# Splitting the group statistics of the first stage between VectorE and ScalarE, and building the convolution mixing matrices from one product per output position

## The chip, the core and the metric

The kernel runs on one core of a Trainium2 chip. All data are float32. The metric is the device time of one execution in microseconds (us): the median of several executions, lower is better.

## The reference, cut to what matters

The input `x` has the shape (4, 96, 256, 256). Two layers follow each other, each a residual block behind a group normalisation.

```python
def _gn(v, G=32, eps=1e-5):
    B_, C_, H_, W_ = v.shape
    g = v.reshape(B_, G, C_ // G, H_, W_)
    m = jnp.mean(g, axis=(2, 3, 4), keepdims=True)
    s = jnp.var(g, axis=(2, 3, 4), keepdims=True)
    return ((g - m) / jnp.sqrt(s + eps)).reshape(v.shape)
...
x = x + _L0_conv_ref(_gn(x), ...)   # window attention over the 3 most similar 8x8 windows, plus a 3x3 depthwise conv in each window
x = x + _L1_conv_ref(_gn(x), ...)   # projections, 3x3 conv, a scan in two directions, normalisation, gate
```

What matters here is at the very beginning. The first layer needs, for each image and group of three channels, the mean and variance of the whole image; for each 8x8 window the maximum of each channel (`dsx = x.reshape(B, C, gh, GS, gw, GS).max(axis=(3, 5))`), from which similar windows are chosen; and the 3x3 depthwise convolution inside windows of 64 positions (`lepe_w`, 9 taps a channel), which the kernel applies as one 64x64 mixing matrix for each channel.

## The kernel before, in words

The program (`program`, near the end of the file) runs stages one after another; each ends with a barrier of all engines (L84), so nothing of a later stage overlaps an earlier one. In order: `setup_weights`, `image_stats`, `group_coefficients` ("g0"), `top_windows`, `window_convs`, `attend`, `group_coefficients` ("g1"), `project_in`, `image_convs`, `scan_pass` twice, `norm_gate_out`.

`setup_weights` loads sixteen small tensors from SP's queue (L116). The last of them, `w_lepe`, copies the 864 convolution taps to all 128 partitions. VectorE (L125) and TensorE (L135) wait until all sixteen have landed; a short chain of products follows.

`image_stats` is the stage that is changed. It does two jobs that have nothing to do with each other.

- The statistics. The image data are read in 128 row tiles, each of 96 channels (partitions) by 2,048 columns (8 rows of 256), 768 KB. SP issues a tile's load (L205) into one of 4 slots of `a_x` once VectorE has freed it. VectorE then runs four `bn_stats` of 512 columns each (L214) and one maximum over the 8x8 windows, a `tensor_reduce` over all 2,048 columns (L217), and frees the slot. VectorE is the only reader of `a_x`.
- The mixing matrices `wconv`, 96 channels by a 128x128 matrix with one 64x64 block for each of two windows. For each group of 4 channels and each of 9 taps ScalarE writes four scaled identities (L174, 128x128 each, scale read from `w_lepe`) and TensorE multiplies them with a shift matrix and adds up over the taps in PSUM (L194, 128x512); after 9 taps ScalarE copies the group to `wconv` (L180). That is 864 scalings, 216 products (each recorded as two matmuls), 24 copies. The shift matrices, 128 x 9 x 128, are loaded by SP ahead of the first tile (L200).

The core of the VectorE loop:

```python
for q in range(RT // 512):
    nc.vector.bn_stats(stats[...], xin[:, s, q * 512:(q + 1) * 512])
nc.vector.tensor_reduce(pooled[...], xin[:, s, :].rearrange("c (r w k) -> c w r k", r=GS, k=GS),
                        AX.XY, ALU.max).then_inc(x_free, 1)
```

`group_coefficients` aggregates the statistics of each of the 4 images (`bn_aggr`, L239, 768 numbers each), turns mean and variance into mean and mean square, averages over the three channels of a group with one product (L270), and takes the reciprocal root through a chain of small VectorE steps (L247 to L265) and one ScalarE `Sqrt` (L276). It is used again, as "g1", before the second layer.

Of the kernel before, what the change touches and what calls it, by code (L numbers as in the profile page):

```python
# [19 lines left out]
RT = GS * W  # L20
PAIRS = GW // 2
TOPK = 3
L = H * W
# [63 lines left out]
def setup_weights(core, w):  # L87

    nc, d = core.nc, core.d
    with core.stage() as k:  # L90
# [16 lines left out]
            (w["group"][:], d["group"]), (w["centre"][:], d["centre"]), (w["mean"][:], d["mean"]),  # L107
            (w["inw"][:], d["in_w_t"]), (w["wo"][:], d["wo_t"]),
            (w["onwb"][:], d["onwb"]), (w["scale"][:], d["scale_w"]),
            (w["lepe"][:], d["lepe_w"].partition_broadcast(128)),  # L110
        ]
        with nc.Block() as block:
            @block.sync
# [28 lines left out]
                mm(p2[0:1, 0:C], bsum[:], w["wp1"][0:C, :]).then_inc(folded, 1)  # L142


def image_stats(core, w, stats, pooled, wconv):

    nc, d = core.nc, core.d  # L150
    x = d["x"].rearrange("b c (g r) w -> c b g (r w)", r=GS)
    CG = 4
    SLOTS = 4
    with core.stage() as k:
        xin = k.sb("a_x", [C, SLOTS, RT])
        x_in = [k.sem(f"a_x_in{s}") for s in range(SLOTS)]
        x_free = k.sem("a_x_free")
        shifts = k.sb("a_shifts", [128, 9, 128])
        taps = k.sb("a_taps", [128, 2, CG, 128])
        pw = [k.ps(f"a_pw{i}", [128, CG * 128]) for i in range(2)]  # L160
        shifts_in, scaled, multiplied, copied = (k.sem("a_" + n) for n in ("shifts_in", "scaled", "multiplied",
                                                                        "copied"))
        with nc.Block() as block:
            @block.scalar
            def _(act):
                act.sem_inc(copied, 2)
                with act.Fori(0, C // (2 * CG)) as i:
                    for g in range(2):
                        for t in range(9):
                            n = g * 9 + t  # L170
# [8 lines left out]
                        act.wait_ge(multiplied, i * 18 + (g * 9 + 11))  # L179
                        nc.scalar.copy(wconv[:, bass.ds(i * (2 * CG * 128) + g * CG * 128, CG * 128)], pw[g][:]  # L180
                                       ).then_inc(copied, 1)

            @block.tensor
            def _(pe):
                pe.sem_inc(multiplied, 2)
                pe.wait_ge(shifts_in, 16)
                with pe.Fori(0, C // (2 * CG)) as i:
                    for g in range(2):

                        pe.wait_ge(copied, i * 2 + (g + 1))  # L190
                        for t in range(9):
                            n = g * 9 + t
                            pe.wait_ge(scaled, i * 18 + (n + 1))
                            nc.tensor.matmul(pw[g][:], shifts[:, 8 - t, :],  # L194
                                             taps[:, n % 2, :, :].rearrange("p c m -> p (c m)"),
                                             start=(t == 0), stop=(t == 8)).then_inc(multiplied, 1)

            @block.sync
            def _(sp):
                sp.dma_start(shifts[:], d["shifts"]).then_inc(shifts_in, 16)  # L200
                with sp.Fori(0, B) as b:
                    with sp.Fori(0, GH // SLOTS) as g:
                        for s in range(SLOTS):
                            sp.wait_ge(x_free, b * GH + g * SLOTS + (s + 1))
                            sp.dma_start(xin[:, s, :], x[:, b, g * SLOTS + s, :]).then_inc(x_in[s], 16)  # L205

            @block.vector
            def _(dve):
                dve.sem_inc(x_free, SLOTS)
                with dve.Fori(0, NT // SLOTS) as g:  # L210
                    for s in range(SLOTS):
                        dve.wait_ge(x_in[s], g * 16 + 16)
                        for q in range(RT // 512):
                            nc.vector.bn_stats(  # L214
                                stats[:, bass.ds(g * (SLOTS * 24) + (s * 24 + q * 6), 6)],
                                xin[:, s, q * 512:(q + 1) * 512])
                        nc.vector.tensor_reduce(  # L217
                            pooled[:, bass.ds(g * (SLOTS * GW) + s * GW, GW)],
                            xin[:, s, :].rearrange("c (r w k) -> c w r k", r=GS, k=GS),
                            AX.XY, ALU.max).then_inc(x_free, 1)  # L220


def group_coefficients(core, w, name, stats, gscale, gbias):

    nc = core.nc
    with core.stage() as k:
# [6 lines left out]
        step, grouped, rooted = k.sem(name + "step"), k.sem(name + "grouped"), k.sem(name + "rooted")  # L233
        per = NT // B * 24
        with nc.Block() as block:
            @block.vector
            def _(dve):
# [5 lines left out]
                nc.vector.tensor_copy(s2[:, 0, :], mv[:, :, 0]).then_inc(step, 1)  # L243
# [23 lines left out]
            @block.tensor  # L267
            def _(pe):
                pe.wait_ge(step, 3)
                nc.tensor.matmul(pg[:, 0:2 * B], w["group"][:], s2[:].rearrange("c a b -> c (a b)"),  # L270
                                 start=True, stop=True).then_inc(grouped, 1)

# [1547 lines left out]
def program(nc, dram, upto=99):  # L1820
    with ExitStack() as ctx:
# [6 lines left out]
        nbr_w = core.sb("nbr_w", [128, NW // 128, TOPK])  # L1828
        nbr_i = core.sb("nbr_i", [128, NW // 128, TOPK], U32)
        with ExitStack() as early:  # L1830
            w["lepe"] = early.enter_context(nc.sbuf_tensor("w_lepe", [128, C * 9], F32))
            setup_weights(core, w)
            wconv = early.enter_context(nc.sbuf_tensor("wconv", [128, C * 128], F32))
            with ExitStack() as pool:
                stats = pool.enter_context(nc.sbuf_tensor("stats", [C, NT * 24], F32))
                pooled = pool.enter_context(nc.sbuf_tensor("pooled", [C, NW], F32))
                image_stats(core, w, stats, pooled, wconv)
                group_coefficients(core, w, "g0", stats, gscale, gbias)
# [61 lines left out]
def arrays(i):  # L1900
# [9 lines left out]
        wp=f(a["L0_conv_Wp"]), bp=f(a["L0_conv_bp"].reshape(1, C)), lepe_w=f(a["L0_conv_lepe_w"].reshape(C * 9)),  # L1910
# [24 lines left out]
```

## Time and profile before

| what | value |
|---|---|
| median of 3 executions | 10,865.41 us |
| all three | 10,865.84, 10,865.41, 10,850.80 us |
| the profiled execution | 10,854.96 us, of which the span of the trace is 10,853.2 us |
| TensorE busy | 9,240.9 us (85%) |
| VectorE busy | 6,901.5 us (64%) |
| ScalarE busy | 5,893.1 us (54%) |
| GpSimd busy | 3,286.6 us (30%) |
| mean granted TensorE clock | 0.91 |

The shares are means over stages with quite different limits. The stage `image_stats` takes the stretch from about 17 us to about 610 us of the span. DMA share in the windows view is the busy share of the 16 DMA engines (1.00 is all of them), GB/s what they moved, PEclk the granted TensorE clock (1.00 is the upper level, 0.50 the lower).

### The profile page before, as it was taken

The numbers are of one execution on the slowest core, as the hardware profiler recorded it, in microseconds if no ns is written. First come the engines' busy times: TensorE is split into PE (matmuls) and PEld (weight loads), VectorE is DVE, ScalarE is ACT, GpSimd is POOL, SyncE is SP. The second block draws the span as 40 slices with busy tenths as digits, with TensorE's granted clock in tenths as the row PEclk, the third lists the DMA queues.
The fourth block names the chain that finished last, engine by engine and source line by source line (L and its number), as shares of the span: only waits on it lengthen the run. The fifth ranks groups of instructions, "written<-read, shape, count | busy, mean of one in ns | idle before, by whom it ended". The sixth has DMA issues, their size and how long they took to land. (4 is left out here: it accounts for less than half of the span.)

```text
span 10853.2 us, 144998 instructions
## 1 busy us (share of the span) xinstructions
PE 9240.9 (85%) x45698; PEld 4897.3 (45%) x45698; DVE 6901.5 (64%) x7457; ACT 5893.1 (54%) x7578; POOL 3286.6 (30%) x2004
## 2 busy tenths in 40 slices
PE   7357888888688888888899968699998999899999
PEld 2024666666577777777533323233332333333333
DVE  9996343434566666666533323299998999755555
ACT  7324444444455555555333323388886777655555
POOL 0000000000233333332000010077776777644444
PEclk8678787878799999989999989899999999999999
DMA  6613666665777777777699999845556777799999
GB/s 170 171 35 87 169 177 171 174 174 158 224 240 238 249 243 246 236 249 238 197 337 333 326 225 311 252 170 177 176 174 221 264 265 264 228 290 277 277 277 275
DMA packets 995022, 2432.58 MB, mean 224 GB/s; under 512 B 461186, under 2 KB 660898, under 8 KB 834978
## 3 DMA queue, kind: packets, MB, share of 16 engines
q1 hardware_dynamic: 525986, 1919.91, 57.5%
q0 software_dynamic: 73472, 407.44, 11.5%
q10 hardware_dynamic: 395264, 100.67, 4.2%
q8 instruction: 256, 4.19, 0.2%
q14 instruction: 44, 0.36, 0.0%
HBM read 1519.41 MB, written 908.33 MB: 224 GB/s over the span
## 5 line engine op out<-in xcount | busy, mean ns | idle before, releaser
L1606 POOL TENSOR_TENSOR s_db<-s_dl,s_ui 128x1024 f32<-128x1024 f32 x384 | 909.8, 2369 | 825.3 <-DVE s_dl L1644 825.3
L1600 POOL TENSOR_TENSOR s_acc<-s_yt,s_acc 128x1024 f32<-128x1024 f32 x384 | 908.3, 2365 | 503.0 <-DVE s_yt L1639 257.8
L1633 DVE TENSOR_TENSOR_SCAN s_hs<-s_da,s_hs,s_p_b 128x1024 f32<-128x1024 f32 x384 | 901.0, 2346 | 39.9
L1814 POOL TENSOR_TENSOR o_gt<-o_tn,o_zi 96x1024 f32<-96x1024 f32 x256 | 601.9, 2351 | 840.9 <-DVE o_tn L1797 840.9
L1494 PE MATMUL s_p_c<-s_xd,s_pick 128*128 128x512 f32 x1536 | 753.4, 613 | 16.1
L1494 PE MATMUL s_p_d<-s_xd,s_wdt 128*128 128x512 f32 x1536 | 736.6, 602 | 7.5 <-DVE s_dl L1644 5.8
L783 PE MATMUL d_p_o<-d_at,d_vt 128*96 128x128 f32 x4096 | 563.8, 297 | 192.9 <-DVE d_pr L943 178.2
L1144 DVE TENSOR_SCALAR p_xo<-p_px,p_bcur 96x1024 f32<-96x1024 f32 x256 | 327.7, 1280 | 577.8 <-PE p_pz L1114 566.4
L1795 DVE TENSOR_TENSOR o_tn<-o_p_y,o_rs 96x1024 f32<-96x1024 f32 x256 | 312.5, 1221 | 583.4 <-ACT o_rs L1771 583.4
L1330 PE MATMUL v_pc<-v_xi,v_band 64*64 64x512 f32 x4608 | 522.8, 604 | 163.7 <-issue 108.6
L515 PE MATMUL l_pt<-w_ident,l_xn 96*128 96x96 f32 x2048 | 388.1, 366 | 293.1 <-ACT l_xt L404 236.7
L915 DVE SCALAR_TENSOR_TENSOR d_mix<-d_near,nbr_w,d_mix 128x1536 f32<-128x1536 f32 x256 | 486.4, 1900 | 221.7 <-DMA d_near<-mid_xg,d_idx 183.0
L783 PEld LDWEIGHTS d_p_o<-d_at,d_vt 128*96 128x96 f32 x4096 | 523.3, 182 | 222.2 <-issue 206.6
L749 PEld LDWEIGHTS d_p_v<-w_wvp,d_cx 96*128 96x128 f32 x4096 | 542.1, 199 | 177.8 <-issue 137.8
L1159 ACT ACTIVATE p_zo<-p_pz,p_bcur 96x1024 f32<-96x1024 f32 x256 | 283.8, 1110 | 623.2 <-DMA mid_zs<-p_zo 383.9
L489 POOL DMA_DIRECT2D mid_part<-l_xr x128 | 64.9, 507 | 1737.5 <-DVE l_xr L478 1549.9
L749 PE MATMUL d_p_v<-w_wvp,d_cx 96*128 96x96 f32 x4096 | 565.7, 283 | 29.4 <-ACT d_vt L865 29.3
L1004 POOL TENSOR_TENSOR d_ex<-d_ex,d_rs 128x512 f32<-128x512 f32 x256 | 291.4, 1138 | 982.7 <-DVE d_rs L956 981.0
L729 PE MATMUL d_p_t<-d_xw,d_gcur 96*97 96x512 f32 x1024 | 522.6, 635 | 75.2 <-issue 71.4
L478 DVE TENSOR_TENSOR l_xr<-l_pw,l_xr 96x512 f32<-96x512 f32 x512 | 351.7, 687 | 363.7 <-PE l_pw L500 363.7
L860 ACT ACTIVATE d_tq<-d_p_t,d_gbcur 97x1024 f32<-97x1024 f32 x256 | 285.3, 1114 | 502.5 <-PE d_p_t L729 499.9
L978 POOL DMA_INDIRECT d_near<-mid_xg,d_idx x384 | 465.4, 1212 | 272.4 <-POOL d_idx L966 98.3
(176 smaller groups left out, 20018.1 us busy)
## 6 DMA issues: line engine op xcount, KB each, us to landing
s_ui<-mid_u SPq DMA_DIRECT2D x384, 512.0 KB, 4.2
a_x<-in_x SPq DMA_DIRECT2D x128, 768.0 KB, 5.2
l_xr<-in_x SPq DMA_DIRECT2D x128, 768.0 KB, 7.4
mid_xg<-l_xn ACTq DMA_DIRECT2D x128, 768.0 KB, 7.3
mid_part<-l_xr POOLq DMA_DIRECT2D x128, 768.0 KB, 7.1
d_pr<-mid_part SPq DMA_DIRECT2D x128, 768.0 KB, 5.5
d_xw<-in_x SPq DMA_DIRECT2D x128, 768.0 KB, 5.3
mid_x<-d_pr SPq DMA_DIRECT2D x128, 768.0 KB, 4.5
```

The lines of the kernel that those rows point to most:

```text
L515: mm = nc.tensor.transpose(pt[g % 2][:, i * C:(i + 1) * C], xn[:, g // GPR % NS, 2 * pair:2 * pair + 2, :].rearrange("c n s -> c (n s)"), ...
L729: mm = nc.tensor.matmul(p_t[:, h * 512:(h + 1) * 512], gcur[:, (side + k // BODY) % 2, :], row[:, lo:lo + 8], start=True, stop=True)
L749: mm = nc.tensor.matmul(p_v[:, j * C:(j + 1) * C], windows(k, lo, lo + 2, side)[0:C].rearrange("c n s -> c (n s)"), w["wvp"][:], start=Tru ...
L783: mm = nc.tensor.matmul(p_o[:, 2 * j:2 * j + 2, :, :].rearrange("c n r k -> c (n r k)"), vt[:, k % 2, j, :], at[:, k % 2, 2 * j:2 * j + 2, ...
L915: nc.vector.scalar_tensor_tensor(quarter(h), near_in[:, piece(h, j), :], nbr_w[:, t, j:j + 1], quarter(h), ALU.mult, ALU.add).then_inc(sum ...
L978: pool.indirect_dma_start(near_in[:, piece(h, j), :], None, near[:], bass.IndirectOffsetOnAxis(idx[:, h % 2, j:j + 1], 0)).then_inc(got[pi ...
L1330: mm = nc.tensor.matmul(pc[j % 2 * GROUPS + 2 * t + r][64 * h:64 * h + 64], band[lines, j % 2, dx, :], xi[lines, j % SLOTS, t, 2 * h:2 * h ...
L1494: mm = nc.tensor.matmul(to[:, h * MM:(h + 1) * MM], lhs[rows, h, :], xd[rows, s % 2, :], start=True, stop=True)
L1600: nc.gpsimd.tensor_tensor(to, yt[:, g, :], to, ALU.add).then_inc(added, 1)
L1606: nc.gpsimd.tensor_tensor(db[:, m, :], dl[:, m, :], ui[:, ss, gg, :], ALU.mult).then_inc(gained, 1)
L1633: nc.vector.tensor_tensor_scan(hs[:, m % 4, r], da[:, m % 2, r], p_b[:, r], hs[:, (m + 1) % 4, last:last + 1], ALU.mult, ALU.add).then_inc ...
L1814: nc.gpsimd.tensor_tensor(gt[:, kk % 4, :], tn[:, kk % 2, :], zi[:, slot(kk), half(kk)], ALU.mult).then_inc(gated, 1)
```

## The change

1. `image_stats` gives ScalarE a part of the statistics. Of each tile's 2,048 columns VectorE takes the first 704 in two `bn_stats` of 352 columns, and still the window maximum over all 2,048. ScalarE takes the other 1,344: one `Copy` with `accum_out` (their sum) and one `Square` with `accum_out` (the sum of squares), their outputs thrown away in two alternating `spill` buffers. SP refills a slot once both VectorE (`x_seen`) and ScalarE (`x_summed`) are through with it.
2. The mixing matrices are built otherwise: for each of the 128 output positions one product of a 9x128 shift matrix with the 9x96 taps gives all 96 channels at once. Four positions share a PSUM tile, and ScalarE copies it to `wconv` (384 columns, written 128 floats apart) behind its two passes, one in each of the last 32 tiles. The 864 scalings, the 216 products and the 24 copies of before go.
3. The shift matrices have nine partitions now, 64 KB each; they and the taps (9x96) are loaded behind the fifth row tile instead of ahead of the first. The copy of the taps to 128 partitions in `setup_weights` goes.
4. The loops of the stage are written out, where they were hardware loops.
5. `group_coefficients` takes the sums: 384 numbers for each `bn_aggr` of "g0", one reduce over the sums, a scaling of the `bn_stats` part by 704/2048, and one step that adds the two parts. For "g1" it does what it did, with one more semaphore.

The diff, cut to its core:

```diff
+    shifts = np.ascontiguousarray(shifts.transpose(1, 0, 2)[::-1])
...
-            (w["lepe"][:], d["lepe_w"].partition_broadcast(128)),
...
+BY_DVE = 704
+def image_stats(core, w, stats, pooled, sums, wconv):
     SLOTS = 4
+    CHUNK = BY_DVE // 2
+    POS = 4
...
+        shifts = k.sb("a_shifts", [9, 128, 128])
+        lepe = k.sb("a_lepe", [9, C])
+        spill = k.sb("a_spill", [C, 2, 2, RT - BY_DVE])
+        pw = [k.ps(f"a_pw{i}", [128, 512]) for i in range(2)]
...
             @block.scalar
             def _(act):
                 act.sem_inc(copied, 2)
-                        for t in range(9):
-                            act.wait_ge(multiplied, i * 18 + (n + 1))
-                            for c in range(CG):
-                                ins = nc.scalar.activation(
-                                    taps[:, n % 2, c, :], w["ident"][:], ACT.Copy,
-                                    scale=w["lepe"][:, bass.ds(i * (2 * CG * 9) + ((g * CG + c) * 9 + t), 1)])
-                            ins.then_inc(scaled, 1)
...
+                def keep(g):
+                    act.wait_ge(multiplied, g + 1)
+                    nc.scalar.copy(wconv[:].rearrange("p (c m) -> p m c", m=128)[:, g * POS:(g + 1) * POS, :],
+                                   pw[g % 2][:, 0:POS * C].rearrange("p (m c) -> p m c", m=POS)).then_inc(copied, 1)
+                for t in range(NT):
+                    act.wait_ge(x_in[t % SLOTS], t // SLOTS * 16 + 16)
+                    part = xin[:, t % SLOTS, BY_DVE:]
+                    if t >= 2:
+                        act.wait_ge(x_summed, t - 1)
+                    nc.scalar.activation(spill[:, t % 2, 0, :], part, ACT.Copy, accum_out=sums[:, 0, t:t + 1])
+                    nc.scalar.activation(spill[:, t % 2, 1, :], part, ACT.Square, accum_out=sums[:, 1, t:t + 1]
+                                         ).then_inc(x_summed, 1)
+                    if t >= NT - 128 // POS:
+                        keep(t - (NT - 128 // POS))
             @block.tensor
             def _(pe):
+                pe.wait_ge(consts, 32)
+                for g in range(128 // POS):
+                    pe.wait_ge(copied, g + 1)
+                    for i in range(POS):
+                        mm = nc.tensor.matmul(pw[g % 2][:, i * C:(i + 1) * C], shifts[:, g * POS + i, :], lepe[:],
+                                              start=True, stop=True)
+                    mm.then_inc(multiplied, 1)
             @block.sync
             def _(sp):
-                sp.dma_start(shifts[:], d["shifts"]).then_inc(shifts_in, 16)
+                for t in range(NT):
+                    if t >= SLOTS:
+                        sp.wait_ge(x_seen, t - SLOTS + 1)
+                        sp.wait_ge(x_summed, t - SLOTS + 1)
+                    sp.dma_start(xin[:, t % SLOTS, :], x[:, t // GH, t % GH, :]).then_inc(x_in[t % SLOTS], 16)
+                    if t == SLOTS:
+                        sp.dma_start(lepe[:], d["lepe_w"]).then_inc(consts, 16)
+                        sp.dma_start(shifts[:], d["shifts"]).then_inc(consts, 16)
             @block.vector
             def _(dve):
+                for t in range(NT):
+                    s = t % SLOTS
+                    dve.wait_ge(x_in[s], t // SLOTS * 16 + 16)
+                    for q in range(2):
+                        nc.vector.bn_stats(stats[:, t * 12 + q * 6:t * 12 + q * 6 + 6],
+                                           xin[:, s, q * CHUNK:(q + 1) * CHUNK])
+                    nc.vector.tensor_reduce(
+                        pooled[:, t * GW:(t + 1) * GW],
+                        xin[:, s, :].rearrange("c (r w k) -> c w r k", r=GS, k=GS), AX.XY, ALU.max).then_inc(x_seen, 1)
...
+def group_coefficients(core, w, name, stats, gscale, gbias, sums=None):
+                if sums is not None:
+                    nc.vector.tensor_reduce(more[:], sums[:].rearrange("c a (b t) -> c a b t", b=B), AX.X, ALU.add)
+                nc.vector.tensor_scalar(s2[:, 0, :], mv[:, :, 0], share, None, ALU.mult).then_inc(step, 1)
...
+                if sums is not None:
+                    dve.wait_ge(step, 3)
+                    nc.vector.tensor_scalar(s2[:, 1, :], s2[:, 1, :], share, None, ALU.mult).then_inc(scaled, 1)
+                    dve.wait_ge(scaled, 1)
+                    nc.vector.scalar_tensor_tensor(s2[:], more[:], 1.0 / L, s2[:], ALU.mult, ALU.add
+                                                   ).then_inc(scaled, 1)
+                else:
+                    dve.sem_inc(scaled, 2)
```

## Rows read from the trace of the kernel before

**Rows 1.** Busy time in stretches of `image_stats`: us from the span's start, then each engine.
```profile
core 0: us, PE busy (x) PEld busy (x) DVE busy (x) ACT busy (x) POOL busy (x), PEclk, DMA share, GB/s
20.00:34.00 14.00, 11.92 (x18) 3.61 (x18) 8.42 (x10) 9.37 (x31) 0.00 (x0) 1.00 1.01 243
...
40.00:386.00 346.00, 262.16 (x410) 73.53 (x408) 346.00 (x379) 278.94 (x849) 0.00 (x0) 0.86 0.68 173
...
386.00:590.00 204.00, 0.40 (x1) 0.00 (x0) 204.00 (x226) 0.59 (x1) 0.00 (x0) 0.51 0.68 172
```

**Rows 2.** Groups of instructions, 17 to 610 us: busy, mean ns of one, idle before.
```profile
L214 DVE BATCH_NORM_STATS2 stats<-a_x 96x512 f32 x512 | 314.7, 674 | 11.6 <-DMA a_x<-in_x 11.6
L217 DVE TENSOR_REDUCE pooled<-a_x 96x2048 f32 x128 | 290.0, 2266 | 0.0
L194 PE MATMUL a_pw<-a_taps,a_shifts 128*128 128x512 f32 x432 | 278.5, 758 | 94.6 <-ACT a_taps L174 91.1
L174 ACT ACTIVATE a_taps<-w_ident,w_lepe 128x128 f32<-128x128 f32 x864 | 268.4, 389 | 42.2 <-PE a_pw L194 34.9
...
L180 ACT COPY wconv<-a_pw 128x512 f32 x24 | 14.1, 586 | 31.2 <-PE a_pw L194 31.2
```

**Rows 3.** Who waited for whom: VectorE in this stage, then SP's queue.
```profile
DVE stats L214 <- DMA a_x<-in_x: 11.6, 1, 11.6
...
SPq L205 <- DVE pooled L217: 484.7, 124, 9.5
```

**Rows 4.** Timeline of VectorE: start us, length us, line; three tiles' steps and the last.
```profile
25.58 2.47 DVE L214 BATCH_NORM_STATS2 stats<-a_x 96x512 f32 x4 [11.64 <-DMA a_x<-in_x]
...
30.16 2.46 DVE L214 BATCH_NORM_STATS2 stats<-a_x 96x512 f32 x4
...
32.54 2.27 DVE L217 TENSOR_REDUCE pooled<-a_x 96x2048 f32 x1
...
34.72 2.46 DVE L214 BATCH_NORM_STATS2 stats<-a_x 96x512 f32 x4
...
607.94 2.27 DVE L217 TENSOR_REDUCE pooled<-a_x 96x2048 f32 x1
```

**Rows 5.** The row tiles' loads: the fourth one's issue, and time from issue to landing.
```profile
19.57 0.78 SPq L205 DMA_DIRECT2D a_x<-in_x  x1
...
DMA to landing us min/median/max: 4.9/5.2/15.6
```

**Rows 6.** Groups of ScalarE by shape, whole span: busy, mean ns of one.
```profile
L1566 ACT ACTIVATE s_ex<-s_ex 128x1024 f32<-128x1024 f32 x384 | 405.9, 1057 | 12.2
...
L404 ACT COPY l_xt<-l_pt 128x384 f32<-128x384 f32 x256 | 211.6, 827 | 231.0 <-PE l_pt L515 141.8 <-issue 89.2
...
L408 ACT COPY l_xt<-l_pm 128x1024 f32<-128x1024 f32 x96 | 97.2, 1012 | 310.6 <-PE l_pm L527 310.6
...
L429 ACT COPY l_coef<-gbias 96x1 f32 x4 | 0.7, 186 | 0.0
```

**Rows 7.** Timeline of ScalarE: eight scalings, one behind the other.
```profile
18.20 2.44 ACT L174 ACTIVATE a_taps<-w_ident,w_lepe 128x128 f32<-128x128 f32 x8
```

**Rows 8.** Timeline of the setup and the beginning of the stage.
```profile
7.23 0.43 SPq L116 DMA_DIRECT2D w_scale<-in_scale_w  x1
...
11.70 0.15 DVE L125 TENSOR_TENSOR bsum<-bvl 96x1 f32<-96x1 f32 x1 [11.70 <-DMA w_lepe<-in_lepe_w]
...
16.59 0.37 SPq L200 DMA_DIRECT2D a_shifts<-in_shifts  x1
...
17.60 22.32 SPq L205 DMA_DIRECT2D a_x<-in_x  x7
```

**Rows 9.** DMA issues, 0 to 20 us: KB, median us from issue to landing.
```profile
a_shifts<-in_shifts SPq DMA_DIRECT2D x1, 576.0 KB, 3.9
...
w_wp<-crow SPq DMA_DIRECT2D x1, 0.4 KB, 1.8
```

**Rows 10.** The aggregation of "g0" on the timeline, and a small reduce of VectorE.
```profile
610.97 14.06 DVE L239 BATCH_NORM_AGGREGATE g0mv<-stats 96x2 f32<-96x768 f32 x4 [0.77 <-PEq L84]
...
L364 DVE TENSOR_REDUCE tot<-ex 128x32 f32<-128x96 f32 x1 | 0.3, 253 | 0.2 <-ACT ex L338 0.2
```

More of the change, by code:

```diff
@@ L156, in image_stats @@
         x_in = [k.sem(f"a_x_in{s}") for s in range(SLOTS)]
[L157 to L162, printed above, removed]
+        shifts = k.sb("a_shifts", [9, 128, 128])
+        lepe = k.sb("a_lepe", [9, C])
+        spill = k.sb("a_spill", [C, 2, 2, RT - BY_DVE])
+        pw = [k.ps(f"a_pw{i}", [128, 512]) for i in range(2)]
+        consts, multiplied, copied, x_seen, x_summed = (
+            k.sem("a_" + n) for n in ("consts", "multiplied", "copied", "x_seen", "x_summed"))
         with nc.Block() as block:
@@ L166, in _ @@
                 act.sem_inc(copied, 2)
-                with act.Fori(0, C // (2 * CG)) as i:
-                    for g in range(2):
-                        for t in range(9):
-                            n = g * 9 + t
-                            act.wait_ge(multiplied, i * 18 + (n + 1))
-                            for c in range(CG):
-                                ins = nc.scalar.activation(
-                                    taps[:, n % 2, c, :], w["ident"][:], ACT.Copy,
-                                    scale=w["lepe"][:, bass.ds(i * (2 * CG * 9) + ((g * CG + c) * 9 + t), 1)])
-                            ins.then_inc(scaled, 1)
-                        act.wait_ge(multiplied, i * 18 + (g * 9 + 11))
-                        nc.scalar.copy(wconv[:, bass.ds(i * (2 * CG * 128) + g * CG * 128, CG * 128)], pw[g][:]
-                                       ).then_inc(copied, 1)
+                def keep(g):
+                    act.wait_ge(multiplied, g + 1)
+                    nc.scalar.copy(wconv[:].rearrange("p (c m) -> p m c", m=128)[:, g * POS:(g + 1) * POS, :],
+                                   pw[g % 2][:, 0:POS * C].rearrange("p (m c) -> p m c", m=POS)).then_inc(copied, 1)
@@ L183, in _ @@
             @block.tensor
             def _(pe):
[L185 to L196, printed above, removed]
+                pe.wait_ge(consts, 32)
@@ L198, in _ @@
+                for g in range(128 // POS):
[4 more added lines that the diff above has]
+                    mm.then_inc(multiplied, 1)
             @block.sync
             def _(sp):
-                sp.dma_start(shifts[:], d["shifts"]).then_inc(shifts_in, 16)
[L201 to L205, printed above, removed]
+                for t in range(NT):
[6 more added lines that the diff above has]
+                        sp.dma_start(shifts[:], d["shifts"]).then_inc(consts, 16)
@@ L207, in _ @@
             @block.vector
             def _(dve):
[L209 to L220, printed above, removed]
@@ L223, in group_coefficients @@
-def group_coefficients(core, w, name, stats, gscale, gbias):
+                for t in range(NT):
[7 more added lines that the diff above has]
+                        xin[:, s, :].rearrange("c (r w k) -> c w r k", r=GS, k=GS), AX.XY, ALU.max).then_inc(x_seen, 1)
@@ L232, in group_coefficients @@
         pg = k.ps(name + "pg", [C, 512])
-        step, grouped, rooted = k.sem(name + "step"), k.sem(name + "grouped"), k.sem(name + "rooted")
-        per = NT // B * 24
+        step, grouped, rooted, scaled = (k.sem(name + n) for n in ("step", "grouped", "rooted", "scaled"))
+        per = NT // B * (24 if sums is None else 12)
+        share = 1.0 if sums is None else BY_DVE / RT
+        more = k.sb(name + "more", [C, 2, B])
         with nc.Block() as block:
@@ L242, in _ @@
                 nc.vector.tensor_tensor(var[:], mv[:, :, 0], mv[:, :, 0], ALU.mult)
-                nc.vector.tensor_copy(s2[:, 0, :], mv[:, :, 0]).then_inc(step, 1)
+                if sums is not None:
+                    nc.vector.tensor_reduce(more[:], sums[:].rearrange("c a (b t) -> c a b t", b=B), AX.X, ALU.add)
+                nc.vector.tensor_scalar(s2[:, 0, :], mv[:, :, 0], share, None, ALU.mult).then_inc(step, 1)
                 dve.wait_ge(step, 2)
                 nc.vector.tensor_tensor(s2[:, 1, :], var[:], mv[:, :, 1], ALU.add).then_inc(step, 1)
+                if sums is not None:
[6 more added lines that the diff above has]
+                    dve.sem_inc(scaled, 2)
                 dve.wait_ge(grouped, 1)
@@ L269, in _ @@
                 pe.wait_ge(step, 3)
+                pe.wait_ge(scaled, 2)
                 nc.tensor.matmul(pg[:, 0:2 * B], w["group"][:], s2[:].rearrange("c a b -> c (a b)"),
@@ L1830, in program @@
         with ExitStack() as early:
-            w["lepe"] = early.enter_context(nc.sbuf_tensor("w_lepe", [128, C * 9], F32))
             setup_weights(core, w)
@@ L1834, in program @@
             with ExitStack() as pool:
-                stats = pool.enter_context(nc.sbuf_tensor("stats", [C, NT * 24], F32))
+                stats = pool.enter_context(nc.sbuf_tensor("stats", [C, NT * 12], F32))
                 pooled = pool.enter_context(nc.sbuf_tensor("pooled", [C, NW], F32))
-                image_stats(core, w, stats, pooled, wconv)
-                group_coefficients(core, w, "g0", stats, gscale, gbias)
+                sums = pool.enter_context(nc.sbuf_tensor("sums", [C, 2, NT], F32))
+                image_stats(core, w, stats, pooled, sums, wconv)
+                group_coefficients(core, w, "g0", stats, gscale, gbias, sums)
                 top_windows(core, pooled, gscale, gbias, nbr_w, nbr_i)
@@ L1909, in arrays @@
         bv_lb=f(np.stack([a["L0_conv_bv"], a["L0_conv_lepe_b"]], axis=1)),
-        wp=f(a["L0_conv_Wp"]), bp=f(a["L0_conv_bp"].reshape(1, C)), lepe_w=f(a["L0_conv_lepe_w"].reshape(C * 9)),
+        wp=f(a["L0_conv_Wp"]), bp=f(a["L0_conv_bp"].reshape(1, C)), lepe_w=f(a["L0_conv_lepe_w"].reshape(C, 9).T),
         in_w_t=f(a["L1_conv_in_proj_w"].T), wo_t=f(a["L1_conv_out_proj_w"].T),
```

2 lines of the change are left out of this document (removed).

## The prediction

> **What bounds the kernel now.** The page's shares say TensorE 85%, but every stage ends with a barrier, so only the stretch of the changed stage counts. The busy times by stretch come first [rows 1]: from 40 to 590 us VectorE is busy all of the time, ScalarE 279 of 346 us and then hardly at all, TensorE likewise, and the DMA engines 0.68 of it at 172 to 173 GB/s. The matrices are ready at 386 us and hide under VectorE's work. The groups of the stage next [rows 2]: VectorE does nothing but `bn_stats` and the window maximum. The waits agree [rows 3]: VectorE waited for a tile once, the first; SP's queue waited 484.7 us in all for VectorE to free slots. So VectorE sets this stage, by 128 equal steps. The timeline gives the step [rows 4]: four `bn_stats` start at 30.16 and the maximum at 32.54 (2.38 us, 0.595 each), and the next tile at 34.72 (the maximum takes 2.18): 4.56 us a tile. The stage's work runs from 25.58 to 607.94 + 2.27 = 610.2 us. A microsecond taken from the step is worth 128.
>
> **VectorE's new step.** From 512 columns (0.595 us) to 2,048 (2.18 us) a column costs 1.03 ns, so a `bn_stats` of 352 costs 0.595 - 160 x 1.03 ns = 0.43 us. Two and the unchanged maximum: 0.86 + 2.18 = 3.04 us, 1.52 less. If nothing else were late, that would be 195 us.
>
> **What is late next: the loads.** Before, a tile had 4.56 us to arrive. How fast can tiles come when all slots are asked for at once? The first four loads show it. Tile 0 landed when VectorE began, at 25.58 [rows 4]; tile 3 was issued at 19.57 and took the longest of all, 15.6 us, so it landed at 35.17 [rows 5]. Three tiles in 9.59 us: 3.20 us each. The windows view agrees [rows 1]: from 20 to 34 us the DMA share is 1.01 at 243 GB/s, and 786,432 bytes at that rate take 3.24 us. Scaled from the quiet stretch, 173 / 0.68 = 254 GB/s, 3.09 us. Ends for a tile: 3.09 and 3.24; I take 3.20, since it was measured with a full queue, which the change brings back. The loads are then the bound, 0.16 us above VectorE.
>
> A rule of the Trainium skill speaks against the change here (DMA: Bandwidth & Descriptors, Latency and other measured facts): rows of HBM that lie a large power of two apart are read slowly, 207 GB/s at 512 KiB. The channels of `x` lie 256 KiB apart. At 207 GB/s a tile would take 3.80 us and the stage 77 us more than in my sum; that is a rival below. The trace shows 243 GB/s for this very transfer, and the sum goes by it.
>
> **ScalarE's new step.** No pass with `accum_out` is in the trace, so I bound it. Rate: copies of 512 and 1,024 columns take 586 and 1,012 ns [rows 2, 6], 0.83 ns a column; an SBUF pass of 1,024 takes 1,057 [rows 6], so one of 1,344 takes 1,057 + 320 x 0.83 = 1,323 ns. Eight scalings of 389 ns ran in 2.44 us, 305 each [rows 2, 7], so passes overlap by 84 ns: 1.24 us, 2.48 for two. The accumulator's read-out costs from nothing to one smallest ScalarE instruction, 186 ns [rows 6], after each pass: 2.48 to 2.85 us. I take 2.84, the careful end, since a result for each partition has to be written somehow. Either way it is below 3.20 and hidden in the first 96 tiles.
>
> In the last 32 tiles a copy of 384 columns comes on top. Its stores are single floats, far apart; the nearest row is a copy that also stores single floats apart, 827 ns for 384 columns [rows 6], against 586 for 512 contiguous ones [rows 2]. Ends: about 0.48 and 0.83 us, 0.74 after the overlap; I take 0.74, for the pattern. ScalarE's step is then 3.58 us, and it, not the loads, sets these tiles: 32 x 0.38 = 12 us (nothing if the read-out and the stores are cheap: 2.48 + 0.4 = 2.88).
>
> **TensorE.** 128 products of 96 columns, four to a tile's step. Even at the price of the wide ones, 0.758 us each [rows 2], four take 3.0 us, and two PSUM tiles are made ahead from the start; ScalarE does not wait. All of the old chain (864 scalings, 24 copies, 432 recorded matmuls) lay beside VectorE's work [rows 1]; taking it out gives nothing by itself.
>
> **Queues.** SP issues the taps' and the shift matrices' loads behind tile 4, so tiles 5 and on queue behind them. The old matrices, as large, took 3.9 us to land [rows 9], of which some 2 us were not transfer (a tiny load takes 1.8). At the full rate 576 KB cost 2.4 us of all engines; all through one of 16 engines it would be 38 us. I take 4. By the Trainium skill (DMA: Bandwidth & Descriptors, Why a DMA increments its semaphore by 16 and not by 1) a transfer of nine rows uses nine engines; a sixteenth of the 243 GB/s each gives an estimate of 4.3 us. SP now waits for two semaphores for a slot; behind it stand only further loads, and while one tile is worked on, three are queued, so 4 slots hold.
>
> **The beginning.** VectorE and TensorE waited for the taps' copy until 11.70 us; the load before it was issued at 7.23 [rows 8], and with 1.8 us to landing [rows 9] is there at about 9.1: 2.5 us gained. The shift matrices were issued at 16.59 and the tiles from 17.60 [rows 8]; the first tile can now go at 14.1 and land after 5.1, near the median [rows 5], at 19.2 instead of 25.58: 6.4 us gained in all.
>
> **The stage's sum.** Tile 95 lands at 19.2 + 95 x 3.20 + 4 = 327.2 and leaves ScalarE at 330.0. Then 32 tiles of 3.58 us: 444.6, against 610.2 before. That is 165.6 us less.
>
> **The coefficients.** "g0" aggregates 384 numbers an image instead of 768: half of 14.06 us [rows 10], 7.0 less. Three small steps come in on the chain: a reduce of 256 columns (0.25 us for 96 [rows 10], about 0.43), and two of at most 0.25: 0.9 more. Net 6 us less. "g1" gets a semaphore increment: nothing. The stages behind it see the same work, later named by the clock alone: at 590 us the granted clock is at the lower level after 200 us without matmuls [rows 1]; with four short products a tile it may be at either, which is worth a few us at most at the start of the next stage, where VectorE is again busy.
>
> **Total.** 165.6 + 6 = 172 us less. The profiled execution took 10,855 us, so 10,683. That execution is 10 us below the median of the three, 10,865.4, from which the sum gives 10,693. I say 10,690.
>
> **The rivals.**
> - *VectorE stays the bound* (loads at 3.09, read-out and stores cheap): the step is 3.1 us throughout. 19.2 + 127 x 3.1 + 3 = 416, 29 us less than my sum: about 10,661. For it: the quiet-stretch rate; against: the measured full queue.
> - *ScalarE becomes the bound*. If accumulation costs more than an instruction of its own, say 1.7 us a pass, the step is 3.4 us and 4.1 in the last 32: 96 x 3.4 + 32 x 4.1 + 19.2 + 4 = 481, 36 us more: about 10,726. It decides from 1.6 us a pass on. For it: no row has this operation; against: all of ScalarE's rows follow one line in columns.
> - *Slow rows*: tiles at 3.80 us (the rule above), 77 us more: about 10,767. Against: the 243 GB/s, though only 14 us of a full queue were seen.
> - *Slower than before*: passes with an accumulator run at half the column rate. Each costs 0.2 + 1,344 x 1.67 ns = 2.44 us, 4.9 a tile, 5.6 in the last 32: 19 + 96 x 4.9 + 32 x 5.6 = 669 us, 59 more than the old 610; with the 6 us of "g0", about 10,918. It decides from 4.5 us of ScalarE a tile on. For it: the same silence of the trace; against: nothing seen on ScalarE runs at half rate except scattered stores.
> - *The change doesn't do what it says*: excluded but for the loads' share; the `bn_stats` columns do shrink.
>
> **Chances.** Forecast 0.55; VectorE bound 0.14; ScalarE bound 0.2; slow rows 0.05; slower 0.04; 0.02 for something not on the list. The range reaches from 10,655 to 10,740: the first three cases with their unknown costs (nothing to 38 us for the nine rows, 12 us for the copies) and the 10 us between profile and median. The forecast's own range is 10,670 to 10,710. A measurement of this kernel can tell about 0.2%, 22 us, from no change; all but the last rival lie well beyond it: faster 0.94, same 0.02, slower 0.04.
>
> **What would show it.** `bn_stats` of 352 columns at 0.43 us start to start; a DMA share near 1.0 at about 243 GB/s up to tile 95; VectorE idle some 0.16 us a tile, ended by the loads; the first tile at about 19 us; the stage's end near 445 us; ScalarE passes of 1.3 us; 0.83 us for the matrix copies and, there, SP waiting for ScalarE; four aggregations in 7 us. Wrong would be: a DMA share well under 1 with VectorE never idle (the loads had room), ScalarE busy without a gap from the first tile on, or stages behind "g0" of another length than before.

## The result, and the profile after

| what | before | after |
|---|---|---|
| median | 10,858.1 us (4 executions, 10,843.1 to 10,865.8) | 10,687.45 us (4 executions, 10,668.65 to 10,702.64) |
| profiled execution | 10,854.96 us | 10,668.65 us |
| work of `image_stats` ends at | 610.2 us of the span | 444.0 us |
| `attend`, first load of `d_xw` to the first aggregation of "g1" | 2,574.2 us | 2,560.0 us |

The ratio is 0.984, 95% interval 0.9824 to 0.9855: 1.6% faster, by 171 us in the medians and 186 in the two profiled executions. The forecast was 10,690. (The column "before" has one execution more than the table ahead of the prediction, and so another median.)

The busy times by stretch, the answer to [rows 1]; the columns are the same:

```profile
core 0: us, PE busy (x) PEld busy (x) DVE busy (x) ACT busy (x) POOL busy (x), PEclk, DMA share, GB/s
60.00:340.00 280.00, 0.00 (x0) 0.00 (x0) 270.17 (x260) 235.89 (x349) 0.00 (x0) 1.00 1.01 244
340.00:440.00 100.00, 60.53 (x240) 53.29 (x240) 96.22 (x94) 99.15 (x154) 0.00 (x0) 1.00 0.97 233
```

VectorE, always busy before, now has gaps, ScalarE more of them; the DMA engines are at a share of 1.01 with 244 GB/s. The waits of the stage and of SP's queue, against [rows 3] (us in total, times, longest), say who makes them wait:

```profile
ACT a_spill L181 <- DMA a_x<-in_x: 63.7, 98, 9.4
...
DVE stats L215 <- DMA a_x<-in_x: 29.2, 27, 9.0
...
SPq L203 <- ACT a_spill L182: 325.6, 124, 11.4
```

Both engines wait for the loads, VectorE in 27 waits of 29.2 us in all, where before it waited once. That SP's queue waits for ScalarE is no sign of a bound by itself: the three loads issued before are still open while it does. The longest waits, 9.4 and 9.0 us, are one event, below.

The groups of the stage, against [rows 2]:

```profile
L217 DVE TENSOR_REDUCE pooled<-a_x 96x32 f32<-96x2048 f32 x128 | 289.9, 2265 | 0.0
L181 ACT ACTIVATE a_spill<-a_x 96x1344 f32<-96x1344 f32 x128 | 169.4, 1323 | 63.8 <-DMA a_x<-in_x 63.7
...
L173 ACT COPY wconv<-a_pw 128x384 f32<-128x384 f32 x32 | 25.4, 795 | 0.0
L182 ACT ACTIVATION_READ_ACCUMULATOR a_spill<-a_x 96x1 f32 x128 | 24.2, 189 | 0.0
```

`accum_out` costs an instruction of its own behind each pass, 189 ns. The timeline of tile 96 and the first matrix copy (start, length) shows how much of it counts; the last line is the last copy, with which the stage's work ends, at 444.04:

```profile
339.69 1.32 ACT L181 ACTIVATE a_spill<-a_x 96x1344 f32<-96x1344 f32 x1 [0.54 <-DMA a_x<-in_x]
339.69 0.95 DVE L215 BATCH_NORM_STATS2 stats<-a_x 96x6 f32<-96x352 f32 x2
340.56 2.26 DVE L217 TENSOR_REDUCE pooled<-a_x 96x32 f32<-96x2048 f32 x1
340.92 0.19 ACT L181 ACTIVATION_READ_ACCUMULATOR a_spill<-a_x 96x1 f32 x1
341.02 1.31 ACT L182 ACTIVATE a_spill<-a_x 96x1344 f32<-96x1344 f32 x1
342.23 0.19 ACT L182 ACTIVATION_READ_ACCUMULATOR a_spill<-a_x 96x1 f32 x1
342.32 0.78 ACT L173 COPY wconv<-a_pw 128x384 f32<-128x384 f32 x1
342.92 1.32 ACT L181 ACTIVATE a_spill<-a_x 96x1344 f32<-96x1344 f32 x1
...
443.22 0.82 ACT L173 COPY wconv<-a_pw 128x384 f32<-128x384 f32 x1
```

What follows a pass starts 1.33 and 1.30 us after it, read-out included: the read-out overlaps on both sides. The copy takes 0.60 us from its start to the next pass. VectorE's two `bn_stats` take 0.87 us. The beginning shows the one long wait:

```profile
20.15 1.32 ACT L181 ACTIVATE a_spill<-a_x 96x1344 f32<-96x1344 f32 x1 [4.67 <-DMA a_x<-in_x]
...
24.06 0.31 SPq L207 DMA_DIRECT2D a_shifts<-in_shifts  x1
...
33.20 1.32 ACT L181 ACTIVATE a_spill<-a_x 96x1344 f32<-96x1344 f32 x1 [0.89 <-DMA a_x<-in_x]
```
```profile
45.32 1.32 ACT L181 ACTIVATE a_spill<-a_x 96x1344 f32<-96x1344 f32 x1 [9.40 <-DMA a_x<-in_x]
```

Tile 4 is started at 33.20, tile 5, the first one behind the nine-row load, at 45.32: 12.1 us, 9 more than a load's time. Few bytes came in around that gap:

```profile
30.00:36.00 6.00, 0.00 (x0) 0.00 (x0) 5.52 (x6) 5.03 (x8) 0.00 (x0) 1.00 1.34 189
36.00:42.00 6.00, 0.16 (x1) 0.17 (x1) 0.33 (x1) 0.00 (x0) 0.00 (x0) 1.00 0.69 101
```

The share of 0.69 alone looks like idle DMA engines, but the six us before it have 1.34, more than all engines can give, and the mean of both is 1.02 at 145 GB/s. The view seems to book the time of the long packets at one place, so whether engines were idle can't be read from it; the low rate can.

The aggregations of "g0", against [rows 10]:

```profile
444.79 7.12 DVE L240 BATCH_NORM_AGGREGATE g0mv<-stats 96x2 f32<-96x384 f32 x4 [1.84 <-PEq L85]
```

### The profile page after: what moved, and what is told of

It reads as the page before. It is cut to its first block and busy times, and to the rows that moved or that the text cites. A ratio compares the mean times of both kernels' runs of the same rounds, so it can differ in the third digit from the quotient of the medians.

```text
span 10666.9 us, 141682 instructions
## 1 busy us (share of the span) xinstructions
PE 9018.5 (85%) x45522; PEld 4870.8 (46%) x45522; DVE 6713.5 (63%) x7204; ACT 5960.9 (56%) x7223; POOL 3294.2 (31%) x2004
```

## The experiments

Each variant but run 8 starts from the kernel after and was profiled once; only two were timed, which is said there. "..." marks what is left out of an edit. "End" is the start of the first aggregation of "g0", about 0.8 us after the stage's last work, and so exact in the trace; it is 610.97 us before and 444.79 us after. Whole times of single executions of one kernel differ by 30 to 50 us and are not used for such differences.

**1. The matrix part alone.** ScalarE's passes go, VectorE takes all columns:

```diff
-BY_DVE = 704
+BY_DVE = RT
-    CHUNK = BY_DVE // 2
+    CHUNK = BY_DVE // 4
...
-                    nc.scalar.activation(spill[...], part, ACT.Copy, accum_out=sums[:, 0, t:t + 1])
-                    nc.scalar.activation(spill[...], part, ACT.Square, accum_out=sums[:, 1, t:t + 1])
-                    for q in range(2):
+                    for q in range(4):
...
-                group_coefficients(core, w, "g0", stats, gscale, gbias, sums)
+                group_coefficients(core, w, "g0", stats, gscale, gbias)
```

> Only the matrix part of the change: the mixing matrices as in the kernel after, but VectorE again runs four bn_stats of 512 over all 2,048 columns and ScalarE does no passes; everything is computed. Theory (the whole gain comes from splitting the statistics; the old matrix chain was hidden): the step of the stage is 4.56 us again, the stage ends near 20 + 128 x 4.56 = 604 us and the whole takes about 10,850 us. The stall behind the nine-row load should be swallowed by the slots in part, as tiles have slack. Rival (taking the 864 scalings and 432 matmuls out gives time by itself, for instance less contention): the step falls below 4.5 us.

Measured: end 607.2 us, and VectorE's timeline has the old step back, 204.53 - 199.96 = 4.57 us, with no matmul beside it (none between 60 and 340 us):

```profile
199.96 2.46 DVE L207 BATCH_NORM_STATS2 stats<-a_x 96x6 f32<-96x512 f32 x4
202.34 2.26 DVE L209 TENSOR_REDUCE pooled<-a_x 96x32 f32<-96x2048 f32 x1
204.53 2.46 DVE L207 BATCH_NORM_STATS2 stats<-a_x 96x6 f32<-96x512 f32 x4
```

In this stage the old matrix chain cost nothing: of the 166 us, the new matrices and the earlier start give 4, the split statistics the rest. The nine-row load cost VectorE one wait of 2.1 us; the slots swallowed the rest.

**2. The statistics split without ScalarE's part**, to see who sets the step.

```diff
-                    nc.scalar.activation(spill[...], part, ACT.Copy, accum_out=sums[:, 0, t:t + 1])
-                    nc.scalar.activation(spill[...], part, ACT.Square, accum_out=sums[:, 1, t:t + 1])
...
-                        sp.wait_ge(x_summed, t - SLOTS + 1)
...
+                nc.gpsimd.memset(sums[:], 1.0)
```

> The kernel after without ScalarE's two passes over each tile: the sums of 1,344 columns are left out (a constant stands for them); the matrix copies stay. Theory (the loads set the step): tiles 6 to 95 still come every 3.2 us, the DMA share stays at 1.0 near 243 GB/s, and the stage ends within 3 us of 444 us. Rival (ScalarE's passes set the step or hold the slots): the step falls to VectorE's own 3.04 us and the stage ends near 425 us.

Measured: end 447.8 us, 3 us later even. Without 2.6 us of ScalarE's work a tile, nothing is gained. In the last 32 tiles neither: the maxima of tiles 96 to 127 start 3.20 us apart, with ScalarE's passes 3.23. The windows row has VectorE idle now and then, as in the kernel after:

```profile
60.00:340.00 280.00, 0.00 (x0) 0.00 (x0) 266.50 (x256) 0.00 (x0) 0.00 (x0) 1.00 1.01 240
```

**3. Near rows.** Each tile from consecutive addresses:

```diff
-    x = d["x"].rearrange("b c (g r) w -> c b g (r w)", r=GS)
+    x = d["x"].rearrange("b c (g r) w -> (b c g) (r w)", r=GS)
...
-                    sp.dma_start(xin[:, t % SLOTS, :], x[:, t // GH, t % GH, :])
+                    sp.dma_start(xin[:, t % SLOTS, :], x[t * C:(t + 1) * C, :])
```

> The kernel after with each tile read from 96 consecutive rows of 8 KB in HBM instead of rows 256 KiB apart; the same bytes in all, but the tiles hold other data, so the channel statistics and windows of this stage are of the wrong pixels. Theory (the 16 DMA engines give 243 GB/s for reads of 8 KB rows, wherever they lie): the step stays at 3.2 us, the stage ends near 444 us. Rival (the spacing of 256 KiB slows the reads): the loads get faster, VectorE's 3.04 us becomes the step and VectorE is never idle after the first tiles; the stage ends near 422 us.

Measured: 248 GB/s instead of 244 from 60 to 340 us, end 440.6, 4 us earlier. The spacing of 256 KiB costs at most some 2%; in the kernel after and runs 2, 4 and 5, with spaced rows, the rate itself lay between 239 and 246 GB/s in this stretch, so even these 2% are not clear of the differences between executions.

**4. Two queues.** SP issues the even tiles, GpSimd the odd ones.

```diff
-                for t in range(NT):
+                for t in range(0, NT, 2):
...
+            @block.gpsimd
+            def _(pool):
+                for t in range(1, NT, 2):
+                    ...
+                    pool.dma_start(xin[:, t % SLOTS, :], x[:, t // GH, t % GH, :]).then_inc(x_in[t % SLOTS], 16)
```

> The kernel after with every second tile's load issued by GpSimd instead of SP, so that two queues are open at once; everything is computed. Theory (the engines themselves are saturated): 243 GB/s and 3.2 us a tile as before, end near 444 us. Rival (one queue does not keep enough reads under way on each engine): the rate rises above 255 GB/s and VectorE's 3.04 us sets the step, end near 425 us.

Measured: 246 GB/s, end 441.7, 3 us earlier. A second queue hardly lifts the rate of 8 KB rows: VectorE's step does not become the bound.

**5. The nine-row load in pieces.**

```diff
-                pe.wait_ge(consts, 32)
+                pe.wait_ge(consts, 144)
...
-                        sp.dma_start(shifts[:], d["shifts"]).then_inc(consts, 16)
+                    if SLOTS <= t < SLOTS + 8:
+                        u = (t - SLOTS) * 16
+                        sp.dma_start(shifts[:, u:u + 16, :], d["shifts"][:, u:u + 16, :]).then_inc(consts, 16)
```

> The kernel after with the nine-row shift matrices loaded as eight loads of 16 positions (9 rows of 8 KB each), one behind each of tiles 4 to 11; everything is computed. In the profile after, tile 5 came 12.1 us after tile 4, 9 us late. Theory A (a nine-row load uses few of the 16 engines, so the bytes wait in the same few rings however they are cut): the 9 us are spread over tiles 5 to 12 and the stage ends at the same 444 us, within 2. Theory B (the 64 KB rows are slow as such, one long row into one partition): most of it goes, the lateness is 4 us or less in all and the stage ends near 439 us.

Measured: end 445.4. The one wait of 9 us is gone; instead tiles 4 to 12 come about 4 us apart (32.66, 36.82, 40.89 and so on to 64.85 us), 8 x 0.82 = 6.6 us late in all, and the loads ran at 240 GB/s afterwards. The end is as theory A has it, and most of the delay stays however the load is cut. That this is because nine rows burden few engines agrees with it and is not shown. Going by the tiles, not by the end, 2 to 3 us of the 9 came from the length of the rows; they are lost in the end among differences of the rate.

**6. More columns for VectorE** (`BY_DVE = 1024`).

> The kernel after with 1,024 columns of each tile for VectorE (two bn_stats of 512) and 1,024 for ScalarE; everything is computed. VectorE's step is then 2 x 0.595 + 2.18 = 3.37 us, above the loads' 3.2; ScalarE's is about 2.1 us, 2.7 in the last 32 tiles. If the bound is the later of loads and VectorE, VectorE is busy without a gap after the start, the DMA share falls to about 0.95, and the stage ends near 455 us (20 + 128 x 3.37 = 451, and what the slots don't swallow of the shift matrices' load). Rival (the end is set by ScalarE): it ends earlier than 444 us.

Measured: end 461.1, 16 us later than after and 6 more than expected. VectorE is busy for all of 100 to 300 us, with a step of 206.75 - 203.37 = 3.38 us:

```profile
203.37 1.28 DVE L215 BATCH_NORM_STATS2 stats<-a_x 96x6 f32<-96x512 f32 x2
204.56 2.28 DVE L217 TENSOR_REDUCE pooled<-a_x 96x32 f32<-96x2048 f32 x1
206.75 1.28 DVE L215 BATCH_NORM_STATS2 stats<-a_x 96x6 f32<-96x512 f32 x2
```

The bound is the later of loads and VectorE, as said. Of the 6 us, 4 are the nine-row load: tile 5 came 11.49 us after tile 4, 8.1 more than a step, where the expectation had 4; the slots swallowed less than I thought. The rest is a step 0.01 us longer and the 0.8 us up to the first aggregation. The DMA share was 0.99 at 234 GB/s, though the loads were no longer the bound.

**7. The same bytes into 128 partitions.**

```diff
-    x = d["x"].rearrange("b c (g r) w -> c b g (r w)", r=GS)
+    x = d["x"].rearrange("b c h w -> (b c h w)").rearrange("(t p f) -> t p f", p=128, f=RT * 3 // 4)
...
-        xin = k.sb("a_x", [C, SLOTS, RT])
+        xin = k.sb("a_x", [128, SLOTS, RT])
...
-                    sp.dma_start(xin[:, t % SLOTS, :], x[:, t // GH, t % GH, :])
+                    sp.dma_start(xin[:, t % SLOTS, 0:RT * 3 // 4], x[t])
...
+                nc.vector.memset(xin[:, :, RT * 3 // 4:], 0.0).then_inc(wiped, 1)
```

> The kernel after with each tile's 768 KB loaded as 128 rows of 6 KB into 128 partitions instead of 96 rows of 8 KB into 96 (from consecutive addresses, as in the run with near rows, so the statistics and windows are of the wrong pixels, with a quarter of each tile zeros). Theory (the rate is that of the engines for such reads, 243 to 248 GB/s): step and end stay, 440 to 445 us. Rival (96 of 128 partitions use only a part of the ways into SBUF): the rate rises towards 300 GB/s, VectorE's 3.04 us sets the step, end near 422 us.

Measured: end 416.3 us, 28 us earlier, VectorE busy without a gap, 258 GB/s with a share of 0.76. The theory that 243 to 248 GB/s is the rate of the engines fell: here VectorE sets the pace, and more than 248 move with a quarter of the share free.

```profile
60.00:340.00 280.00, 15.51 (x63) 13.82 (x63) 280.00 (x277) 253.58 (x379) 0.00 (x0) 1.00 0.76 258
```

**8. The kernel before once more**, for what happens behind the stage.

> The kernel before, unchanged, for a second trace of it. The stages behind the changed one took 13 us less in the profile after than in the profile before, 14 in attend and 8 in window_convs. Theory (this is the scatter of those two stages between executions): here they again differ by some 10 us from the first trace, on either side, while all other stages stay within 3 us. Rival (the change shortens them, through what it leaves in the clock or in the queues): they are again at 2,574 and 1,776 us, and every variant of the kernel after is below that.

Measured: `attend` 2,575.0 us, the same as the first time; the whole 10,859.72. The scatter that the theory assumed did not show. See run 12.

**9. Half rows.** After run 7, the length of the rows and the number of partitions were both open. Each tile is loaded by two loads, of columns 0 to 1,023 and 1,024 to 2,047:

```diff
-                    sp.dma_start(xin[:, t % SLOTS, :], x[:, t // GH, t % GH, :]).then_inc(x_in[t % SLOTS], 16)
+                    for h in range(2):
+                        cols = slice(h * (RT // 2), (h + 1) * (RT // 2))
+                        sp.dma_start(xin[:, t % SLOTS, cols], x[:, t // GH, t % GH, cols]).then_inc(x_in[t % SLOTS], 16)
...
-                    dve.wait_ge(x_in[s], t // SLOTS * 16 + 16)
+                    dve.wait_ge(x_in[s], t // SLOTS * 32 + 32)
```

> The kernel after with each tile loaded by two loads of 96 rows of 4 KB instead of one of 96 rows of 8 KB; everything is computed. The run with 128 partitions moved 258 GB/s at a DMA share of 0.76, 340 GB/s for a full share, where 96 rows of 8 KB give 243 to 254. Theory P (the number of partitions written makes the difference): nothing changes, 243 GB/s at a share of 1.0, end of the stage 441 to 448 us, whole time as the kernel after, about 0.984 of before. Rival R (long rows are slow, 6 KB rows were better than 8 KB rows): 4 KB rows are better still, VectorE's 3.04 us becomes the step, end near 422 us.

Measured, timed in four executions: ratio to before 0.9805 (0.9788 to 0.9823), median 10,645.29 us; end 424.5, 20 us earlier than after. What the rival foretold came. VectorE's own 3.04 us is now the step (204.68 - 201.63 = 3.05), and the stretch shows it busy all but throughout:

```profile
60.00:340.00 280.00, 10.09 (x40) 8.89 (x40) 279.37 (x275) 250.80 (x372) 0.00 (x0) 1.00 1.02 257
```
```profile
201.63 0.94 DVE L217 BATCH_NORM_STATS2 stats<-a_x 96x6 f32<-96x352 f32 x2
202.49 2.26 DVE L219 TENSOR_REDUCE pooled<-a_x 96x32 f32<-96x2048 f32 x1
204.68 0.94 DVE L217 BATCH_NORM_STATS2 stats<-a_x 96x6 f32<-96x352 f32 x2
...
416.94 2.27 DVE L219 TENSOR_REDUCE pooled<-a_x 96x32 f32<-96x2048 f32 x1
...
422.89 0.86 ACT L173 COPY wconv<-a_pw 128x384 f32<-128x384 f32 x1
```

The last two lines show a new bound at the end. VectorE is through at 419.2 us, ScalarE only at 423.75: in the last 32 tiles its two passes and the copy start 3.20 us apart, tile after tile, longer than VectorE's step, and ScalarE ends the stage 4.5 us later than VectorE would. Runs 7 and 10 show the same 3.20 us.

This is the fastest kernel of the study that computes everything.

**10. 96 rows of 6 KB**, a quarter of each tile not loaded (zeros stand for it), from near rows as in run 3.

> The kernel after with only 1,536 of each tile's 2,048 columns loaded, 96 rows of 6 KB; the last quarter of each tile is zeros, so a quarter of the input is left out. A tile is 589,824 bytes, and VectorE's 3.04 us should be the step in either case, so 194 GB/s move. Theory P (partitions): the share is that of 96 rows, 194 / 254 = 0.76. Rival R (row length): the share is that of the 6 KB rows into 128 partitions, 194 / 340 = 0.57.

Measured: 194 GB/s at a share of 0.69, between the two values; neither theory alone.

```profile
60.00:340.00 280.00, 13.77 (x56) 12.32 (x56) 280.00 (x277) 253.99 (x378) 0.00 (x0) 1.00 0.69 194
```

Per unit of share, 96 rows of 8 KB give 254 GB/s (173 at 0.68, [rows 1]), 96 of 6 KB give 281, 128 of 6 KB give 340. By this, 128 partitions are better than 96. On the length of the rows the measure is not steady enough to decide: the 173 GB/s of 8 KB rows came at a share of 0.64 in run 12's trace, which makes 270, run 6 gives 236 (234 at 0.99), and run 9's rows of 4 KB 252 (257 at 1.02).

**11. Both ends.** Run 4 with GpSimd's tiles in partitions 32 to 127:

```diff
-                    pool.dma_start(xin[:, t % SLOTS, :], ...)
+                    pool.dma_start(xin[32:128, t % SLOTS, :], ...)
...
+                nc.vector.memset(xin[0:32, :, :], 0.0).then_inc(wiped, 1)
```

> The run with two queues, with GpSimd's tiles (every second one) loaded into partitions 32 to 127 instead of 0 to 95, SP's into 0 to 95; the engines still read partitions 0 to 95, so in every second tile the channels are shifted by 32 and the first 32 are zeros. Each load still writes 96 partitions of 8 KB rows, but the two that are under way together reach all 128. Theory P2 (the ways into single groups of partitions are the limit, and 96 partitions use some of them fully and others half): the two kinds of tile balance each other, the rate passes 260 GB/s, VectorE's 3.04 us sets the step, VectorE is hardly ever idle. Rival (a load of 96 rows runs at 243 to 254 GB/s whatever partitions it and its neighbour write): as with two queues before, 246 GB/s at a share of 1.0. [...]

Measured: 243 GB/s at a share of 1.02, VectorE idle as in the kernel after. The end, 455.9, is late because the wiping of the slots ahead took 6.9 us and the first tile came at 28.2 instead of 20.1. Theory P2 fell: reaching all 128 partitions with loads of 96 does not help. P2 was made from the sets of partitions that share a port, which the Trainium skill (DMA: Bandwidth & Descriptors, The descriptor swizzle) lists for a transfer to 128 partitions. No run here tests such sets by themselves.

**12. Run 1 timed**, twelve executions.

> The first run again (new matrices, statistics all on VectorE), now timed. In its one profiled execution the changed stage ended 3.8 us earlier than in the kernel before, and attend took 23 us less. Theory (scatter between executions): the median is 4 us below the kernel before, ratio 0.9995 or so, not to be told from 1. Rival (the new matrix part, or the written-out loops, shorten attend as well): 15 to 30 us below, ratio 0.997 to 0.9985.

Measured: ratio 0.9985 (0.9975 to 0.9996), median 10,837.57 against 10,852.47 us: 15 us, of which the stage gives 3.6 (end 607.4). The rival's 15 to 30 us fit; the 4 us of the theory lie at the edge of the interval, which runs from 4 to 27 us. `attend` took 2,558.4 us here, 16 less than in the two traces of the kernel before.

## Why the prediction held, point by point, and where it did not

- *VectorE set the stage; its new step is 3.04 us.* Right. 0.87 us for the two `bn_stats` and 3.05 us a tile where nothing else is late (run 9). That the old matrix chain was free in its stage is right too (run 1: 4.57 us a tile with it gone).
- *The loads become the bound at 3.20 us a tile.* Right in size: from tile 5 to tile 96, (339.69 - 45.32) / 91 = 3.23 us. Shown by run 2 (no gain without ScalarE's passes) and by run 9 (20 us gained by nothing but other loads). The rival with slow rows is out: rows 256 KiB apart cost at most 2% (run 3). Its price was also too high: in the sum above the last 32 tiles already take 3.58 us, so tiles of 3.80 us would have added 64 us, not 77. The sum of the first rival, 416, leaves out the 4 us of the nine-row load that it needs as well.
- *ScalarE's step.* The pass with its read-out was put at 1.43 us; it takes 1.31, for the read-out overlaps. The copy was put at 0.74; it takes 0.60. In tile 96 that is 1.33 + 1.30 + 0.60 = 3.23 us of ScalarE, and 3.20 where nothing is late (runs 7, 9 and 10), not 3.58. So ScalarE's step is a load's time. ScalarE was busy for 99.15 of the 100 us from 340 on and does pace most of these tiles, as the prediction had it, but at a cost of almost nothing (run 2), and the 12 us laid on them nearly vanish: from tile 96's start to the end are 444.04 - 339.69 = 104.4 us, 32 x 3.26.
- *The nine-row load, 4 us.* Mis-sized: 9 us (tile 5). The estimate of 4.3 us from the Trainium skill (DMA: Bandwidth & Descriptors, Why a DMA increments its semaphore by 16 and not by 1) took a full rate for each of nine engines, and does not come out. The 145 GB/s from 30 to 42 us agree with few engines at work for the load, and so does run 5, where 6.6 us stay however it is cut; what makes it twice the estimate is open.
- *The beginning.* VectorE's first wait ended at 9.20 us (forecast 9.1), the first tile was there at 20.15 (19.2).
- *The sum.* The end came at 444.0 us, forecast 444.6. That is two errors against each other: tile 96 came 9.3 us late (5 for the nine rows, 1 at the beginning, 3 for 3.23 instead of 3.20), and the last 32 tiles took 10 us less.
- *"g0", 6 us.* Right: 7.12 us for the aggregations, and from their start to the next stage 11.6 us instead of 17.8. `top_windows` behind it gives 2 us back: 329.4 us up to the first load of the stage after it, instead of 327.3.
- *"The stages behind it see the same work."* This step failed. `attend` took 2,574.2 and 2,575.0 us in two traces of the kernel before and 2,548 to 2,565 in all twelve traces with the new matrix part, run 1's and run 12's among them. So it comes with that part (or the written-out loops), not with the statistics, and it is hardly scatter, though only two traces stand against the twelve. What does it is open: the waits of `attend` shrink a little everywhere, and its clock stays at 0.91. Nor is it settled what it is worth outside a profiled execution: the medians before and after differ by 171 us, which the stage and "g0" explain with 172, but the interval, 157 to 191 us, has room for it.

The point forecast was close also because of the errors that cancelled; what carried it is the queue-full rate read from the first four tiles.

## What to carry to other kernels

When a busy engine sheds work, look for the next bound where it is already visible: the first few transfers of a stage, issued back to back, show what the loads can do. Here that was 3.20 us against an engine's 3.04, and it capped the gain. Then ask whether that rate belongs to the bytes or to the shape of the transfer; splitting each load in two gave 20 us more for a few changed lines. Then look at the next bound again: with the loads out of the way, ScalarE's last 32 tiles set the end. And a load that has few rows should not be put into a stream that sets the pace.

## What was not expected of the hardware

- Where the loads were the bound, 96 rows of 8 KB were read at 239 to 248 GB/s, whatever their spacing, their queue, or the partitions of the neighbouring load. Two loads of 96 rows of 4 KB brought at least 257 GB/s, and 128 rows of 6 KB at least 258. Whether the gain of run 9 comes from the shorter rows or from twice as many loads being open was not separated.
- The DMA share does not tell a bound by itself: it stood at 1.02 in run 9 with 257 GB/s and at 0.99 in run 6 with 234 GB/s, both with VectorE all but never waiting. In short windows it can pass 1 (1.34 above). Only the consumer's waits told the cases apart.
- A nine-row load of 576 KB held up everything behind it for 9 us, where the same bytes in 128 rows, with nothing large ahead of them, had landed in 3.9 us [rows 9].
- `accum_out` is a separate read-out of 189 ns behind each pass; back to back, what follows a pass of 1,344 columns still starts 1.30 to 1.33 us after it, about the length of the pass alone (1.31 to 1.32).
- A copy of 384 columns from PSUM with stores 512 bytes apart took 795 ns, much the same as one with stores 16 bytes apart (827, [rows 6]).
